# Routing of the last two batches at other places, fewer routing operations, and one of four planes added by TensorE

## The edit

Batch 6 is routed, and its scatters are issued, ahead of the pair loop; batch 7 is routed in pairs 2 to 5, its scatters stand behind those of pair 4. DVE's order in the last batches and in the tail changes with it. Group scores, slot rows and tile counts are worked out in fewer DVE operations; a region's base row is put into the running sum of chosen rows. `up(0, 0)` and `up(0, 1)` are issued inside the last two steps of the pair loop. The shared results go to two bank pairs in turn, and the fourth plane of blocks 0 to 2 is added there by PE, with a matmul against the identity.

```diff
@@ -731,17 +733,31 @@
                         lambda k: [esh[:, n, s, k * D + m * P:k * D + (m + 1) * P] for s in range(2)],
                         lambda k: [v[:, :, k, :] for v in z_at(tb)], range(KC)).then_inc((g_raw, u_raw)[m], 1)
 
+            def y_bank(tb):
+
+                return bk2(4 + 2 * (tb % 2))
+
             def down(tb):
                 pe.wait_ge(hT_split, SH * (tb + 1))
                 if tb == 0:
                     pe.wait_ge(y_copied, PAIRS)
-                else:
-                    pe.wait_ge(y_added, tb)
-                for t in range(TPB):
-                    last = product(bk2(4)[:, t * D:(t + 1) * D],
-                                   lambda n: [w[:, (SH * tb + n) % 4, t * P:(t + 1) * P] for w in hT],
-                                   lambda n: [esh[:, n, s, 2 * D:3 * D] for s in range(2)], range(SH))
+                elif tb > 1:
+                    pe.wait_ge(y_added, tb - 1)
+                for m in range(2):
+                    for t in range(2 * m, 2 * m + 2):
+                        for n in range(SH):
+                            for i, (a, w) in enumerate(passes([u[:, (SH * tb + n) % 4, t * P:(t + 1) * P] for u in hT],
+                                                              [esh[:, n, s, 2 * D:3 * D] for s in range(2)])):
+                                last = pe.matmul(y_bank(tb)[:, t * D:(t + 1) * D], a, w, start=t == 2 * m and n == 0 and i == 0,
+                                                 stop=tb == TB - 1 and t == 2 * m + 1 and n == SH - 1 and i == 2)
                 last.then_inc(dn_raw, 1)
+
+            def add_plane(tb):
+                pe.wait_ge(fin_in[tb], 16 * TOPK)
+                for m in range(2):
+                    last = pe.matmul(y_bank(tb)[:, m * BLK:(m + 1) * BLK], ident[:], fin[tb][3][:, m * BLK:(m + 1) * BLK],
+                                     start=False, stop=True)
+                last.then_inc(plane_added, 1)
 
             def plan_rows(i):
...
             tile_transposes(0)
             tile_transposes(1)
             for k in range(PAIRS + 2):
                 if k < PAIRS:
                     tile_gate_up(k)
+                if k == PAIRS:
+                    up(0, 0)
                 if 0 <= k - 1 < PAIRS:
                     tile_hidden(k - 1)
                 if k + 2 < PAIRS:
                     tile_transposes(k + 2)
+                if k == PAIRS + 1:
+                    up(0, 1)
                 if 0 <= k - 2 < PAIRS:
                     tile_down(k - 2)
+                if k == 0:
+                    last_transposes(7)
                 if k == 1:
-                    last_transposes(7)
-                if k == 3:
-                    positions(6)
                     logits(7)
-                if k == 7:
+                if k == 4:
                     positions(7)
-                if k == 11:
+                if k == 8:
                     plan_rows(1)
-            for o in range(SH):
-                up(o, 0)
-                up(o, 1)
+            up(1, 0)
+            up(1, 1)
             for tb in range(TB):
                 if tb + 1 < TB:
                     for o in range(SH * (tb + 1), SH * (tb + 2)):
                         up(o, 0)
                         up(o, 1)
+                if tb:
+                    add_plane(tb - 1)
                 down(tb)
...
@@ -1395,13 +1416,10 @@
                 dve.wait_ge(score_made, a + 1)
                 if a == 0:
                     dve.wait_ge(tables_made, 2)
-                link(dve.tensor_tensor(biased[:], score[:], ebias.unsqueeze(1).broadcast_to([P, TT, E]), ALU.add))
-                v = biased[:].rearrange("p t (q c) -> p (t q) c", c=2)
-                dve.tensor_tensor(cand[:, :, :, 1:3].rearrange("p t g a -> p (t g) a"), v[:, :, 0].rearrange("p (q a) -> p q a", a=2),
-                                  v[:, :, 1].rearrange("p (q a) -> p q a", a=2), ALU.add)
-                link(dve.tensor_tensor(larger.rearrange("p t g a -> p (t g a)"), v[:, :, 0], v[:, :, 1], ALU.max))
-                link(dve.tensor_tensor(cand[:, :, :, 0], larger[:, :, :, 0], larger[:, :, :, 1], ALU.add))
-                link(dve.tensor_reduce(gs, cand, AX.X, ALU.max))
+                link(dve.tensor_tensor(biased[:], score[:].rearrange("p t (g i) -> p (t g) i", g=GROUPS).unsqueeze(2).broadcast_to([P, TT * GROUPS, 2, EG]),
+                                       ebias.rearrange("p (q i) -> p q i", i=EG).unsqueeze(2).broadcast_to([P, TT * GROUPS, 2, EG]), ALU.add))
+                link(dve.tensor_tensor(pair_sums, biased[:, :, 0, :].unsqueeze(2).broadcast_to([P, TT * GROUPS, 2, EG]), next_bias, ALU.add))
+                link(dve.tensor_reduce(gs.rearrange("p t g -> p (t g)"), pair_sums, AX.XY, ALU.max))
 
             def group_mask(a):
                 d4 = gdiff.rearrange("p (t g h) -> p t g h", t=TT, g=GROUPS)
@@ -1411,7 +1429,7 @@
                 link(dve.tensor_reduce(grank, d4, AX.X, ALU.add))
                 link(dve.scalar_tensor_tensor(out=masked[:].rearrange("p t (g e) -> p (t g) e", g=GROUPS),
                                               in0=grank.rearrange("p t g -> p (t g)").unsqueeze(2).broadcast_to([P, TT * GROUPS, EG]),
-                                              scalar=float(TOPG), in1=biased[:].rearrange("p t (g e) -> p (t g) e", g=GROUPS),
+                                              scalar=float(TOPG), in1=biased[:, :, 0, :],
                                               op0=ALU.is_lt, op1=ALU.mult))
                 link(dve.tensor_scalar(masked[:], masked[:], 0.0, None, ALU.add))
 
@@ -1425,27 +1443,29 @@
                 link(dve.tensor_tensor(onehot[:], top_i[:, :, 0:TOPK].unsqueeze(3).broadcast_to([P, TT, TOPK, E]),
                                        iota_e.unsqueeze(1).unsqueeze(1).broadcast_to([P, TT, TOPK, E]), ALU.is_equal))
                 if a and a != FIRST_NB:
-                    with nc.allow_low_precision(reason="sums of at most 16 ones are exact in bf16"):
-                        dve.tensor_reduce(sel_sum[:, a, :], selb[:, 0:TT * a, :].rearrange("p t e -> p e t"), AX.X, ALU.add)
+                    sum_before(a)
                 with nc.allow_low_precision(reason="sums of at most 16 ones are exact in bf16"):
-                    dve.tensor_reduce(selb[:, TT * a:TT * (a + 1), :], onehot[:].rearrange("p t k e -> p t e k"), AX.X, ALU.add
+                    dve.tensor_reduce(chosen_by(a), onehot[:].rearrange("p t k e -> p t e k"), AX.X, ALU.add
                                       ).then_inc(sel_made, 1)
                 if a == FIRST_NB - 1 or a == NB - 1:
                     dve.wait_ge(sel_made, a + 1)
-                    with nc.allow_low_precision(reason="sums of at most 16 ones are exact in bf16"):
-                        dve.tensor_reduce(sel_sum[:, a + 1, :], selb[:, 0:TT * (a + 1), :].rearrange("p t e -> p e t"), AX.X, ALU.add
-                                          ).then_inc(sum_made, 1)
+                    sum_before(a + 1).then_inc(sum_made, 1)
+
+            def sum_before(a):
+                with nc.allow_low_precision(reason="whole numbers of at most 256 are exact in bf16"):
+                    return dve.tensor_reduce(chosen_before(a), chosen[:, (TT + 1) * (a - 1):(TT + 1) * a, :].rearrange("p t e -> p e t"),
+                                             AX.X, ALU.add)
 
             def combine_weights(a):
                 dve.wait_ge(sel_made, a + 1)
-                link(dve.tensor_tensor(weight[:], selb[:, TT * a:TT * (a + 1), :], score[:], ALU.mult))
-                link(dve.tensor_reduce(wsum, weight[:], AX.X, ALU.add))
+                link(dve.tensor_tensor(weight, chosen_by(a), score[:], ALU.mult))
+                link(dve.tensor_reduce(wsum, weight, AX.X, ALU.add))
                 link(dve.tensor_scalar(wsum, wsum, 1e-20, None, ALU.add))
                 link(dve.reciprocal(winv, wsum))
-                dve.scalar_tensor_tensor(out=zrow[:, a % 2, :, META:META + E], in0=weight[:], scalar=SCALE,
+                dve.scalar_tensor_tensor(out=zrow[:, a % 2, :, META:META + E], in0=weight, scalar=SCALE,
                                          in1=winv.unsqueeze(2).broadcast_to([P, TT, E]), op0=ALU.mult, op1=ALU.mult)
                 nth = masked[:].rearrange("p t e -> p (t e)")
-                link(dve.tensor_tensor_scan(nth, ones_e[:], selb[:, TT * a:TT * (a + 1), :].rearrange("p t e -> p (t e)"),
+                link(dve.tensor_tensor_scan(nth, ones_e[:], chosen_by(a).rearrange("p t e -> p (t e)"),
                                             float(TT * a) / (NT * P), ALU.mult, ALU.add))
                 dve.scalar_tensor_tensor(out=zrow[:, a % 2, :, META + E:META + 2 * E], in0=masked[:], scalar=float(NT * P),
                                          in1=token.unsqueeze(2).broadcast_to([P, TT, E]), op0=ALU.mult, op1=ALU.add).then_inc(c_made, 1)
...
@@ -1453,13 +1473,10 @@
             def slot_rows(a):
                 dve.wait_ge(pos_raw, a + 1)
```

(178 more changed lines are left out.)

14 lines of the change are left out of this document (4 added, 10 removed).

## The computation

```python
# x: (8, 256, 256), ctx: (8, 77, 256), float32
x = x + xattn(layernorm(x), ctx, ctx, ...)   # 16 heads, l2-normed q and k, no softmax, then an MLP of 1024 with gelu
x = x + ffn(layernorm(x), ...)

def ffn(h, router_weight, e_bias, gate_w, up_w, down_w, sh_gate_w, sh_up_w, sh_down_w):
    x = h.reshape(-1, 256)                             # 2048 tokens
    scores = sigmoid(x @ router_weight.T)              # 16 experts in 4 groups of 4
    sc = scores + e_bias
    group_scores = top_k(sc.reshape(T, 4, 4), 2)[0].sum(-1)
    gidx = top_k(group_scores, 2)[1]                   # 2 groups of 4 stay
    tidx = top_k(where(group in gidx, sc, 0.0), 4)[1]  # 4 experts for each token
    tw = take(scores, tidx); tw = 2.5 * tw / (tw.sum(-1) + 1e-20)
    routed = sum of tw[e] * (silu(x @ gate_w[e].T) * (x @ up_w[e].T)) @ down_w[e].T over the 4 experts
    shared = (silu(x @ sh_gate_w.T) * (x @ sh_up_w.T)) @ sh_down_w.T
    return routed + shared
```

## The kernel as it stood

| | before |
|---|---|
| time, median of 3 runs | 566.09 us (563.96 to 566.51) |
| time of the profiled execution | 567.24 us |
| its span | 565.5 us |
| PE busy | 484.1 us (86%) |
| DVE busy | 390.9 us (69%) |
| POOL busy | 318.9 us (56%) |
| ACT busy | 309.1 us (55%) |
| chain that ended last | PE 52%, DVE 20%, POOL 12%, issue 8% |

### One profiled run, no edit

How to read it: one execution, slowest core, us unless ns; L and a number is a source line. 1 busy time by engine, 2 the same in 40 slices (tenths; PEclk the granted TensorE clock), 3 DMA queues, 4 the chain that set the end, 5 groups by cost and what they waited for, 6 DMA issues and landing times.

```text
span 565.5 us, 10456 instructions
## 1 busy us (share of the span) xinstructions
PE 484.1 (86%) x3400; PEld 440.5 (78%) x3400; DVE 390.9 (69%) x893; ACT 309.1 (55%) x561; POOL 318.9 (56%) x317
## 2 busy tenths in 40 slices
PE   6899988999998798799789888698882999999942
PEld 5477777789997698689689887687872999997832
DVE  4754656777699477786686988677771576753786
ACT  4467455764748337356275557457441687875310
POOL 5487866537354764656665567512777666674000
PEclk9999999999999989899899998879787899999986
DMA  6246059999999800101001543355544666643952
GB/s 214 75 144 228 3 188 306 307 335 335 321 331 339 308 15 21 64 1 54 32 30 56 178 172 107 134 168 172 186 150 148 190 202 201 204 145 123 403 215 79
DMA packets 33913, 97.32 MB, mean 172 GB/s; under 512 B 5213, under 2 KB 22469, under 8 KB 33093
## 3 DMA queue, kind: packets, MB, share of 16 engines
q1 hardware_dynamic: 26389, 76.43, 42.0%
q0 software_dynamic: 6912, 19.93, 9.5%
q10 hardware_dynamic: 560, 0.30, 0.3%
HBM read 74.33 MB, written 60.06 MB: 238 GB/s over the span
## 4 chain that ended last, share of the span: by engine, by line
PE 52%; DVE 20%; POOL 12%; issue 8%; DMA 3%; ACT 2%; SPq 1%; DVEq 0%; POOLq 0%; ACTq 0%
PE bank L499 33%; POOL slots L1914 7%; PE bank L713 7%; PE bank L536 3%; DVE acc L1682 3%; PE bank L556 3%; PE bank L763 2%; DVE qnT_lo L374 2%; POOL choices L1931 2%; DMA slots<-zrow,slot_row 2%; DVE qn L1315 1%; POOL rs_n L1820 1%; DMA kv_z<-in_ctx 1%; PE bank L799 1%; DVE kv_z L1228 1%
## 5 line engine op out<-in xcount | busy, mean ns | idle before, releaser
L1931 POOL DMA_INDIRECT choices<-ybuf,dest_tile x80 | 77.3, 967 | 43.0 <-ACT ybuf L1150 26.8
L1914 POOL DMA_INDIRECT slots<-zrow,slot_row x64 | 73.2, 1144 | 32.9 <-issue 17.6
L1820 POOL TENSOR_TENSOR rs_n<-rs_n,half 128x16 f32<-128x16 f32 (+1 forms) x24 | 71.5, 2981 | 2.0
L499 PE MATMUL bank<-ew,zTr_hi 128*128 x320 | 63.2, 295 | 0.4 <-DVE hp L1658 0.4
L499 PEld LDWEIGHTS bank<-ew,zTr_hi 128*128 128x128 f32 x320 | 52.6, 202 | 0.9 <-issue 0.7
L499 PE MATMUL bank<-ew,zTr_lo 128*128 x160 | 46.8, 292 | 0.0
L713 PE MATMUL bank<-w_hi,h_hi 128*128 128x256 f32 x128 | 38.1, 297 | 2.9 <-DVE h_lo L374 1.6
L763 PE MATMUL bank<-ident,zg 128*128 128x128 f32 x160 | 26.9, 295 | 14.1 <-DMA zg<-slots 14.1
L499 PE MATMUL bank<-W_hi,qnT_hi 128*128 128x256 f32 x128 | 37.3, 292 | 1.5 <-DVE qnT_lo L374 1.5
L499 PE MATMUL bank<-xnT_hi,w_hi 128*128 128x256 f32 x128 | 37.5, 293 | 0.5 <-DVE xnT_lo L374 0.5
L374 DVE TENSOR_TENSOR zTr_lo<-bank,zTr_hi 128x512 fp32r<-128x512 f32 x40 | 27.5, 688 | 15.0 <-ACT zTr_hi L1130 12.9
(11 more groups left out here) (241 smaller groups left out, 1630.8 us busy)
## 6 DMA issues: line engine op xcount, KB each, us to landing
slots<-pad_block SPq DMA_DIRECT2D x16, 2304.0 KB, 23.5
zg<-slots SPq DMA_DIRECT2D x80, 144.0 KB
fin<-choices SPq DMA_DIRECT2D x16, 512.0 KB, 11.1
ew_raw<-in_experts SPq DMA_DIRECT2D x16, 384.0 KB, 4.4
qn<-in_L_xattn_w SPq DMA_DIRECT2D x4, 512.0 KB, 4.7
acc<-in_x SPq DMA_DIRECT2D x4, 512.0 KB, 5.6
out<-acc SPq DMA_DIRECT2D x4, 512.0 KB, 3.3
choices<-ybuf,dest_tile POOLq DMA_INDIRECT x80, 2.6
```

The lines of the kernel that those rows point to most:

```text
L499: last = pe.matmul(out_, a, b, start=(n == 0 and m == 0), stop=(n == len(chunks) - 1 and m == 2))
L1820: return pool.tensor_tensor(dst, dst, half[0:dst.shape[0], 0:n], ALU.pow)
L1914: pool.indirect_dma_start(slots, bass.IndirectOffsetOnAxis(slot_row[:, a % 2, TOPK * t + j:TOPK * t + j + 1], 0), zrow[:, a % 2, t, :], No ...
L1931: pool.indirect_dma_start(choices, bass.IndirectOffsetOnAxis(dest_tile[:, k % 8, t:t + 1], 0), ybuf[k % 8][:, t, :], None).then_inc(y_out[ ...
```

## Expected

PE was taken to bound most of the span, but not where the change acts, and DVE the tail. 12.8 + 1 + 1 - 2 + 2.5 + 1.5 + 0.5 = 17.3 us gave about 549 us, range 542 to 558.

## Timing with the edit

Change in run time: -3.0%.

The kernel after the change takes 549.49 us (median of 4 runs, 546.22 to 550.74), against 566.3 us before (median of 4, 563.96 to 566.65): a ratio of 0.9703, 95% interval 0.9652 to 0.9753, or 16.8 us by the medians. The profiled execution after took 546.22 us, the fastest of the four, so its span differs from that of before by more than the medians do: 544.5 against 565.5 us.

What follows compares the result with a forecast made beforehand.

Steps and rivals of the forecast that it cites:

- The main cause: At pair 16: its loads wait for batch 7's scatters; these end some 25 us sooner and the wait goes.
- Idle time freed in the loop: PE idle time: 12.8 us freed from 405 to 437 us, about 1 us more from 369 to 405.
- The clock: A fuller PE spends less time below the full clock: 1 us gained.
- The later start: Ahead of the loop: batch 6's routing and scatters, with batch 7's norm waiting behind four, cost 2 us.
- Slow scatters: Batch 6's eight scatters at 5.17 us each, 41 us instead of 10: about 580 us; chance of slower 0.02.
- The tail: DVE's tail: three adds to PE save 3.7 us, one shared add of 1.23 us moves in; 2.5 us remain.
- The shorter routing chains: On the path of the middle batches, some tenths for each: 1.5 us gained.
- The first shared products inside the loop: First shared products issued inside the pair loop: 0.5 us gained.

Runs made afterwards that it cites:

- second execution: The kernel after the change, unchanged, profiled again with the last set of runs beside the kernel before: span 549.3 us.
- second set of runs: The last two runs, on one chip beside the kernel before: the kernel after unchanged, 549.73 us, and with the fourth plane added by VectorE again, 554.1 us.

## Looking back

### Why the prediction was right

It gave 549 us, 542 to 558, and the time is 549.49 us. Its main mechanism is the one that the runs show, but that the number came out within 1 us is luck: errors in the terms of its sum cancelled. In the second execution of the kernel after, whose span is 16.2 us below that of before, the first 17 pairs gave 19.4 us where 14.8 were forecast for idle time and clock together. Against that, the start of pair 0 cost 1.4 us more than forecast, the tail gave 2.0 less, the stages ahead of the last attention result gave 1.1 of 1.5, and the pairs after the 17th took 1.5 us longer where 0.5 less was forecast. Term by term:

- **The main cause, as forecast: the loads of pair 16 waited for scatters that stood late in GpSimd's queue.** With the routing and scatters of batches 6 and 7 put back to their old places, and all else as after, the kernel took 563.75 us, against 549.49 (549.73 in a second set of runs). With GpSimd's queue alone put back it took 557.85 us, and PE stood idle for 11.67 us at pair 16, against 0.78 after. Between the first product of pair 0 and the transposes of pair 17 lie 71.56 us before, 51.75 after, 64.03 with the old queue and 70.78 with all places back.
- **Idle time freed in the loop: 12.8 us at pair 16 and 1 us between pairs were forecast, 12.6 came in all** (17.1 to 4.5 us in these 17 pairs; to 3.6 in the second execution). The total was right and its split was not. The 12.8 us were all of PE's idle time from 405 to 437 us, of which the wait at pair 16 was 9.96; it fell to 0.78, so 9.2 us came there and 3.4 from the rest, most of it PE's waits for VectorE between the pairs, which fell from 5.9 to 1.6 us.
- **The clock: 1 us was forecast, about 7 came** (5.7 in the second execution). This is the worst-sized term. PE does nearly the same products (383 records against 389) in 47.19 us of busy time and not 54.16, with the granted clock at 0.97 and not 0.84. In the 10.5 us ahead of pair 0 after the change, with PE busy for only 2.27 us, the granted clock was 0.51, near the lower of its two levels, 1.2 and 2.4 GHz; in the next 47.5 us, with 43.77 us busy, it was 0.96. The Trainium skill, "TensorE: Matmul & The Clock Gate", section "What's actually happening", says that "the default state is throttled, and activity releases the throttle". The trace agrees: in the 78 us after this stretch, where PE is never idle for long, the clock is 1.00 in both kernels.
- **The later start: 2 us were forecast; counted from the last attention result it was 2.55** (35.92 us before, 38.47 after), and 3.4 in the second execution (39.29). The reason named was right: VectorE has to pass batch 7's norm before the first tile, and the root for it stood behind four scatters. With the root put ahead of them, VectorE's wait of 3.61 us was gone and that distance fell to 34.76 us, against 38.46 in a run on the same chip with the root behind them. With all places back it was 32.57 us, 3.35 less than before. What is left of the new order there (batch 5's routing and scatters come earlier) would account for that, but the two executions come from different sets of runs, and no run shows it. The forecast had not split the two.
- **Slow scatters, the way in which it could have ended slower, did not come.** Batch 6's took 0.96 to 1.43 us each, 1.76 at most in the second execution, not 5.17.
- **The tail: 2.5 us were forecast, 2.0 and 0.5 came in two executions** (46.08 before; 44.06 and 45.55 after). Both parts were larger than thought. With the fourth plane back on VectorE the tail takes 49.69 us: moving three adds to PE is worth 4.1 us against the second execution, which ran on the same chip. The rest of the new tail costs about 3.6 (49.69 less the 46.08 of before), not the 1.2 us that the forecast gave for one shared add that moves. The rows put this down to the order of VectorE's work, behind which TensorE waits 4.80 us for an input of block 3 in that run (1.84 us in the kernel after, not at all before); no run put that order back alone.
- **The shorter routing chains: 1.5 us were forecast and are not shown.** With the longer chains the last attention result came 0.3 to 0.9 us later than in three runs on the same chip, while the same instructions up to there differ by up to 4.9 us between the sets of runs. The time, 553.28 us with an interval of 0.9663 to 0.9819 of before, doesn't tell them apart from the kernel after either.
- **The first shared products inside the loop: 0.5 us were forecast.** No run took them out; this stays open. So does the reason for which the pairs after the 17th took 78.23 us in one execution and 79.65 in the other, at a clock of 1.00 in both.

### What to carry to other kernels

When an engine's in-order queue issues both the transfers that the next stage needs and the results of this one, ask of each entry who waits for it: sixteen scatters went out 20 to 32 us earlier, and with the old order of that queue alone put back 17 pairs took 12.3 us longer. A root that stood behind four of the scatters gave part of that back at the start. When a wait is removed in front of TensorE, count the clock as well: here a stretch that lost 12.6 us of idle time also lost 7.0 us of busy time, as the granted clock rose from 0.84 to 0.97 (13.5 and 5.7 us in the second execution). In a tail that one engine bounds, look at its order after taking work off it, since a short operation that another engine waits for may now stand behind a long one; here that is read from one wait, of 4.80 us with all sixteen adds on VectorE, and was not tried by itself.

### What was not expected of the hardware

An indirect DMA on GpSimd took 0.96 us in 121 of its 144 issues in the kernel before, and 4.15 and 5.17 us in two of them. POOL's timeline of the kernel before, and VectorE's at the same time:

```profile
350.68 4.15 POOL L1914 DMA_INDIRECT slots<-zrow,slot_row  x1 [0.30 <-issue]
355.13 5.17 POOL L1914 DMA_INDIRECT slots<-zrow,slot_row  x1 [0.30 <-issue]
```

```profile
350.71 1.81 DVE L374 TENSOR_TENSOR ew<-ew_raw,ew 128x768 fp32r<-128x768 f32 x2
352.44 0.68 DVE L374 TENSOR_TENSOR h_lo<-hf,h_hi 128x512 fp32r<-128x512 f32 x1
353.05 0.94 DVE L374 TENSOR_TENSOR ew<-ew_raw,ew 128x768 fp32r<-128x768 f32 x1
...
355.31 1.81 DVE L374 TENSOR_TENSOR ew<-ew_raw,ew 128x768 fp32r<-128x768 f32 x2
357.05 0.68 DVE L374 TENSOR_TENSOR h_lo<-hf,h_hi 128x512 fp32r<-128x512 f32 x1
357.65 1.81 DVE L374 TENSOR_TENSOR ew<-ew_raw,ew 128x768 fp32r<-128x768 f32 x2
```

While VectorE ran these splits, whose two inputs both lie in SBUF, back to back, each of the two DMA instructions lasted until a run of them was over: they ended 0.84 us after it (354.83 and 360.30 us, the runs at 353.99 and 359.46). One of 3.17 us in the kernel after, for batch 5, did the same, and so did two of 3.16 and 4.30 us in the run with all places back. The DMA after the change and the last split of the run beside it:

```profile
346.88 3.17 POOL L1919 DMA_INDIRECT slots<-zrow,slot_row  x1 [0.30 <-issue]
```

```profile
348.26 0.95 DVE L381 TENSOR_TENSOR ew<-ew_raw,ew 128x768 fp32r<-128x768 f32 x1
```

The Trainium skill, "SBUF — State Buffer", section "SBUF: two separate sides", says that a VectorE operation with two SBUF inputs and a GpSimd operation that reads SBUF take an exclusive lock of a shared port pair, and that "the other fully blocks". These rows fit that; but after the change four such splits ran from 361.77 to 365.39 us beside scatters of 0.96 and 1.43 us, so it isn't every such meeting, and no run here took the splits away.
